# Window attention and edge search: work moved from VectorE to ScalarE and GpSimd, and merged instructions

## The edit

The upper bound that the norm's epsilon puts on 1/norm is taken by a minimum in the same VectorE instruction that multiplies queries and keys by it, in one instruction of 256 columns. ScalarE therefore takes the logarithm straight from the product's bank, with a tiny bias. ScalarE writes the two masked copies of the keys, with `kscale` as its scale. The second, 64-row transpose of the input rows is gone: ScalarE writes the one transpose twice, side by side. GpSimd subtracts the row maxima. The search compares all 7 columns of a strip in one instruction and sums them in a second one.

```diff
--- before.py
+++ after.py
@@ tiles @@
-        xT = [sb(f"xT{i}", [P, 192]) for i in range(2)]
+        xT = [sb(f"xT{i}", [P, 2, P]) for i in range(2)]
+        xT2 = [t[:, :, :].rearrange("p k c -> p (k c)") for t in xT]
-        nm = [sb(f"nm{i}", [P, 2 * P]) for i in range(2)]
-        qn = [sb(f"qn{i}", [P, P]) for i in range(2)]
+        qkn = [sb(f"qkn{i}", [P, 2 * P]) for i in range(2)]
@@ -472,7 +473,7 @@
                     if p.has(2):
                         p.wait("sq", 2)
-                        p.wait("nmax", 1)
+                        p.wait("rs", 1, 2, 1)
                         nc.tensor.matmul(p_n[:, 0:256], same_head[:, :], sq[p.slot(2)][:, :], start=True, stop=True).then_inc(S["norm"], 1)
                     if p.has(3):
@@ -502,18 +503,18 @@
                     if p.has(1):
                         r = p.slot(1)
-                        p.wait("qkn", 1)
-                        p.wait("logit", 0, 3, 1)
+                        p.wait("kn", 1)
+                        p.wait("logit", 0, 2, 1)
                         p.wait("x1", -4)
                         for w in range(2):
                             for g in range(GRP):
                                 rows = slice(32 * g, 32 * g + 32)
-                                mm = nc.tensor.matmul(p_s[64 * w:64 * w + 64, g, 0:P], qn[r][rows, 64 * w:64 * w + 64],
+                                mm = nc.tensor.matmul(p_s[64 * w:64 * w + 64, g, 0:P], qkn[r][rows, 64 * w:64 * w + 64],
                                                       kn[r][rows, w, :, :], start=True, stop=True)
                         mm.then_inc(S["scores"], 1)
                     if p.has(-3):
                         p.wait("oT", -3)
-                        p.wait("logit", 0, 3, 1)
+                        p.wait("logit", 0, 2, 1)
                         p.wait("x1", -4)
                         nc.tensor.matmul(p_proj, oT[p.slot(-3)][:, :], wproj[:, :], start=True, stop=True).then_inc(S["proj"], 1)
                     if p.has(-2):
@@ -528,8 +529,7 @@
                         p.wait("on", -1, 2)
                         p.wait("xT", 3)
                         p.wait("oT", -3)
-                        nc.tensor.transpose(p_xT[:, 0:P], xh[r][:, :], ident[:, :])
-                        nc.tensor.transpose(p_xT[:, P:192], xh[r][0:64, :], ident[0:64, 0:64]).then_inc(S["xTp"], 1)
+                        nc.tensor.transpose(p_xT, xh[r][:, :], ident[:, :]).then_inc(S["xTp"], 1)
                     if p.has(0):
                         p.wait("prob", 0)
@@ -547,6 +547,12 @@
                         p.wait("qk", 3)
                         p.wait("norm", 1)
                         nc.gpsimd.tensor_tensor(sq[r][:, :], qk[r][:, :], qk[r][:, :], ALU.mult).then_inc(S["sq"], 1)
+                    if p.has(0):
+                        q = p.slot(0)
+                        p.wait("logit", 0, 2)
+                        p.wait("prob", -2)
+                        top = mx[q][:, :].rearrange("p (h o) -> p h o", o=1).to_broadcast([P, HEADS, 64])
+                        nc.gpsimd.tensor_tensor(lm[q][:, :, :], lg[q][:, :, :], top, ALU.subtract).then_inc(S["lm"], 1)
                     at, j = (p.i, p.u // PPS), p.u % PPS
                     if 0 <= p.u < HALF and j < 3:
@@ -595,13 +601,13 @@
                         nc.scalar.activation(vb[64:128, :, :, 16:32], pv[64:128, ::-1, :, 16:32], ACT.Copy).then_inc(S["v"], 1)
                     if p.has(2):
                         r = p.slot(2)
-                        p.wait("nmax", 2)
-                        nc.scalar.activation(nl[r][:, :], nm[r][:, :], ACT.Ln).then_inc(S["rs"], 1)
+                        p.wait("norm", 2)
+                        nc.scalar.activation(nl[r][:, :], p_n[:, 0:256], ACT.Ln, bias=eps[:, 2:3]).then_inc(S["rs"], 1)
                         p.wait("rs", 2, 2, 1)
                         p.wait("qkn", 0)
                         nc.scalar.activation(rs[r][:, :], nl[r][:, :], ACT.Exp, scale=-0.5).then_inc(S["rs"], 1)
                     if p.has(0):
-                        p.wait("logit", 0, 3)
+                        p.wait("lm", 0)
                         p.wait("pTp", -2)
                         nc.scalar.activation(pr[p.slot(0)][:, :], lm[p.slot(0)][:, :, :].rearrange("p h k -> p (h k)"), ACT.Exp).then_inc(S["prob"], 1)
                     if p.has(-2):
@@ -612,11 +618,20 @@
                     if p.has(4):
                         p.wait("xTp", 4)
                         p.wait("qkvp", 2)
-                        nc.scalar.activation(xT[p.slot(4)][:, :], p_xT, ACT.Copy).then_inc(S["xT"], 1)
+                        twice = p_xT.rearrange("p (o c) -> p o c", o=1).to_broadcast([P, 2, P])
+                        nc.scalar.activation(xT[p.slot(4)][:, :, :], twice, ACT.Copy).then_inc(S["xT"], 1)
                     if p.has(0):
                         p.wait("pTp", 0)
                         p.wait("outp", -2)
                         nc.scalar.activation(pT[p.slot(0)][:, :, :], p_pT[:, :, :], ACT.Copy).then_inc(S["pT"], 1)
+                    if p.has(2):
+                        r = p.slot(2)
+                        p.wait("qkn", 2)
+                        p.wait("scores", 0)
+                        for e in range(2):
+                            ins = nc.scalar.activation(kn[r][:, :, e, :], qkn[r][:, P:2 * P].rearrange("p (w k) -> p w k", w=2),
+                                                       ACT.Copy, scale=kscale[:, 1 + e:2 + e])
+                        ins.then_inc(S["kn"], 1)
                     strip, s, j = p.strip(0)
                     if j == 2 and p.has(0) and p.has(PPS):
                         p.wait("xh", 4 - PPS)
@@ -694,16 +710,9 @@
                         bias = bm[:, bass.ds(last_row(v, strip) * 2 + int(j == PPS - 1), 1), :].rearrange("p o (g k) -> p (o g) k", g=GRP)
                         nc.vector.tensor_tensor(lg[q][:, :, :].rearrange("p (g e) k -> p g (e k)", g=GRP),
                                                 p_s[:, :, 0:P], bias, ALU.add).then_inc(S["logit"], 1)
-                    if p.has(2):
-                        p.wait("norm", 2)
-                        p.wait("rs", 0, 2)
-                        nc.vector.tensor_scalar(nm[p.slot(2)][:, :], p_n[:, 0:256], QK_EPS, None, ALU.max).then_inc(S["nmax"], 1)
-                    if p.has(0):
-                        p.wait("logit", 0, 3, 1)
+                    if p.has(0):
+                        p.wait("logit", 0, 2, 1)
                         nc.vector.tensor_reduce(mx[q][:, :], lg[q][:, :, :], AX_X, ALU.max).then_inc(S["logit"], 1)
-                        p.wait("logit", 0, 3, 2)
-                        top = mx[q][:, :].rearrange("p (h o) -> p h o", o=1).to_broadcast([P, HEADS, 64])
-                        nc.vector.tensor_tensor(lm[q][:, :, :], lg[q][:, :, :], top, ALU.subtract).then_inc(S["logit"], 1)
                     if p.has(-1):
                         r = p.slot(-1)
@@ -727,12 +736,8 @@
                         p.wait("rs", 2, 2)
                         p.wait("qk", 2)
                         p.wait("scores", 0)
-                        nc.vector.tensor_tensor(qn[r][:, :], qk[r][:, 0:P], rs[r][:, 0:P], ALU.mult)
-                        for e in range(2):
-                            ins = nc.vector.scalar_tensor_tensor(
-                                kn[r][:, :, e, :], qk[r][:, P:2 * P].rearrange("p (w k) -> p w k", w=2), kscale[:, 1 + e:2 + e],
-                                rs[r][:, P:2 * P].rearrange("p (w k) -> p w k", w=2), ALU.mult, ALU.mult)
-                        ins.then_inc(S["qkn"], 1)
+                        p.wait("kn", 0)
+                        nc.vector.scalar_tensor_tensor(qkn[r][:, :], rs[r][:, :], QK_EPS ** -0.5, qk[r][:, :], ALU.min, ALU.mult).then_inc(S["qkn"], 1)
                     if p.has(-3):
                         strip, s, j = p.strip(-3)
                         p.wait("proj", -3)
@@ -1542,49 +1547,56 @@
     def gather_blocks(self, pool, at, cols):
         s = at[1] % 2
-        self.wait(pool, "lv1", at, 4)
-        self.wait(pool, "lv2", at, 3, back=2)
+        self.wait(pool, "lv1", at, 5)
+        self.wait(pool, "lv2", at, 4, back=2)
         pool.sem_inc(self.S["passed"], 1)
         for j in cols:
             self.nc.gpsimd.indirect_dma_start(out=self.got1[s][:, j, :], out_offset=None, in_=self.blocks,
                                               in_offset=bass.IndirectOffsetOnAxis(ap=self.i1[s][:, j:j + 1], axis=0)).then_inc(self.S[f"block{s}"], 16)
-    def count(self, out, q, table):
-        for j in range(PPS):
-            t = table(j)
-            ins = self.nc.vector.tensor_scalar(self.junk[:, j, 0:t.shape[-1]], t, q[:, j:j + 1], None, ALU.is_lt, ALU.add, accum_out=out[:, j:j + 1])
-        return ins
+    def below(self, q, table):
+        n = table.shape[-1]
+        return self.nc.vector.tensor_tensor(self.junk[:, :, 0:n], table, q[:, :].rearrange("p (j o) -> p j o", o=1).to_broadcast([P, PPS, n]), ALU.is_lt)
+
```

(48 more changed lines are left out.)

## The program it belongs to

```python
def _l2norm(x, eps=1.55e-05):
    return x * jax.lax.rsqrt(jnp.maximum(jnp.sum(x * x, axis=-1, keepdims=True), eps))
...
q, k, v = (qkv[..., 0, :], qkv[..., 1, :], qkv[..., 2, :])
q = _l2norm(q) * jnp.exp(scale)
k = _l2norm(k)
attn = jnp.einsum('bnhqd,bnhkd->bnhqk', q, k)
...
attn = attn + bias + jnp.asarray(_SHIFT_MASK)
attn = jax.nn.softmax(attn, axis=-1)
out = jnp.einsum('bnhqk,bnhkd->bnhqd', attn, v)
```

## Where the time went without the edit

| what | before |
|---|---|
| time, median of 3 runs | 11895.97 us (11894.98 to 11912.09) |
| time of the profiled execution, its span | 11908.63 us, 11906.7 us |
| busy in the span: PE, VectorE, ScalarE, GpSimd | 5237.0, 5992.9, 3466.3, 6201.5 us |
| VectorE, 600 to 3600 us: busy | 2659.85 of 3000 us |
| bound on the norms, L700 | 415 ns each |
| query product L730; key products L732, a pair of them | 288 ns; 0.61 us together |
| one count, 64 or 128 elements, L1555 | 272 or 342 ns, and 82 or 83 ns for its accumulator |
| 896 elements on VectorE in one instruction, L669 | 1059 ns |
| ScalarE's copy to `xT`, 192 elements, L615 | 325 ns |
| four transposes of the probabilities on PE, L538, at two places | 1.11 us (at 1801.28), 0.66 us (at 1807.96) |

### One profiled run, no edit

The page is one execution under the profiler, slowest core; times in us unless marked ns, Lnnn a source line. Parts: engine busy times, 40 slices in busy tenths (PEclk is TensorE's granted clock), DMA queues, the critical chain, the costliest instruction groups (busy, mean ns, idle before and its releaser), DMA issues. The chain is left out here.

```text
span 11906.7 us, 134931 instructions
## 1 busy us (share of the span) xinstructions
PE 5237.0 (44%) x32541; PEld 3458.0 (29%) x32541; DVE 5992.9 (50%) x19017; ACT 3466.3 (29%) x8040; POOL 6201.5 (52%) x6287
## 2 busy tenths in 40 slices
PE   0114777888885999786323222232322222232000
PEld 0113666666664666554101111110111111011000
DVE  9997889898996555553212111111212121111588
ACT  0002555555552333333212111111211121121233
POOL 0001444444441111376777777777777777777676
PEclk9756888888886999887666666665666666566555
DMA  0001111111112111354222222222222222222365
GB/s 20 0 0 43 29 29 32 29 32 29 32 29 71 48 48 47 88 144 111 45 41 46 43 42 45 42 47 38 49 40 42 44 43 46 39 48 40 128 225 221
DMA packets 1329633, 658.98 MB, mean 55 GB/s; under 512 B 1058560, under 2 KB 1246574, under 8 KB 1324654
## 3 DMA queue, kind: packets, MB, share of 16 engines
q1 hardware_dynamic: 1146286, 576.49, 17.8%
q0 software_dynamic: 183104, 80.22, 6.3%
HBM read 344.86 MB, written 313.71 MB: 55 GB/s over the span
## 5 line engine op out<-in xcount | busy, mean ns | idle before, releaser
L1832 POOL DMA_INDIRECT gr_rec<-rec,gr_idx x4096 | 3984.4, 973 | 1546.7 <-issue 1209.8
L1857 PE MATMUL gr_p_h<-gr_tT,gr_w 128*128 128x512 f32 x1568 | 847.0, 694 | 3996.5 <-ACT gr_hT L1891 3964.5
L1976 DVE TENSOR_SCALAR gr_pen<-gr_same 128x64 f32<-128x64 f32 x64 | 12.5, 196 | 3486.8 <-DMA gr_rec<-rec,gr_idx 3486.8
L1857 PEld LDWEIGHTS gr_p_h<-gr_tT,gr_w 128*128 128x128 f32 x1568 | 346.7, 226 | 4477.8 <-ACT gr_hT L1891 4049.6
L549 POOL TENSOR_TENSOR at_sq<-at_qk 128x256 f32<-128x256 f32 x392 | 261.8, 668 | 2356.9 <-ACT at_qk L591 2355.8
L1904 ACT ACTIVATE gr_ee<-gr_dd 128x512 f32<-128x512 f32 x64 | 40.3, 629 | 3918.4 <-DVE gr_dd L1995 3918.4
L1862 PE MATMUL gr_p_y<-gr_hT,gr_w 128*128 128x512 f32 x1568 | 688.9, 592 | 0.0
L1956 DVE STREAM_TRANSPOSE gr_z<-gr_yb 128x2048 f32<-128x2048 f32 x98 | 226.5, 2311 | 894.9 <-ACT gr_yb L1896 862.0
L2131 POOL DMA_INDIRECT cb_a<-scan,cb_idx x392 | 508.9, 1298 | 141.5 <-issue 113.3
L1891 ACT ACTIVATE gr_hT<-gr_p_h,gr_b 128x512 f32<-128x512 f32 x784 | 518.0, 688 | 188.9 <-PE gr_p_h L1857 185.4
L1342 POOL DMA_INDIRECT adst<-co_rec,co_idx x448 | 424.1, 947 | 212.0 <-issue 146.3
(11 more groups left out here) (366 smaller groups left out, 14189.8 us busy)
## 6 DMA issues: line engine op xcount, KB each, us to landing
y<-gr_z SPq DMA_DIRECT2D x392, 256.0 KB, 5.2
cb_y<-y SPq DMA_DIRECT2D x28, 3584.0 KB, 13.2
gr_rec<-rec,gr_idx POOLq DMA_INDIRECT x4096, 2.4
scan<-gr_out SPq DMA_DIRECT2D x64, 768.0 KB, 3.5
at_xs<-in_x_win SPq DMA_DIRECT2D x56, 448.0 KB, 3.8
x<-at_x SPq DMA_DIRECT2D x56, 448.0 KB, 4.2
ff_x<-x SPq DMA_DIRECT2D x56, 448.0 KB, 3.3
x<-ff_x SPq DMA_DIRECT2D x784, 32.0 KB
```

The source lines that it names most:

```text
L1832: nc.gpsimd.indirect_dma_start(out=rec[s][:, j, :], out_offset=None, in_=rec_dram, in_offset=bass.IndirectOffsetOnAxis(ap=idx[s][:, j:j + ...
L1857: nc.tensor.matmul(p_h[m % 4][:, :], w1[:, P * m:P * (m + 1)], tT[b.k][:, :], start=True, stop=True).then_inc(S["hp"], 1)
```

## Measured

Faster: a run takes 1.7% less time than it did.

| | before | after |
|---|---|---|
| time, median of 8 runs | 11896.48 us (11883.58 to 11912.09) | 11689.35 us (11675.31 to 11706.61) |
| ratio, 95% interval | | 0.9826 (0.9815 to 0.9837) |
| pairs squared between 1500 and 2400 us | 136 | 149 |
| us per pair there (900 / pairs) | 6.62 | 6.04 |

The kernel is 207 us faster. All of it is attention: 0.58 us a pair times 392 is 227 us, and in the two profiles the stages behind it begin some 217 us earlier (the first gather of edge records starts at 5570.8 us before and at 5353.6 us after).

A forecast was written before the change was run, and what follows sets the result against it. Attention was to be bound by a ring of waits through four engines: 5.7 us at mixed clock, about 6.1 with uneven steps and the loop's turn. Saving 0.5 to 0.6 us times 392, about 215, gave 11,680 us (11,500 to 11,870).

The forecast's parts named there:

- A ring through four engines ends last: Attention: products, copies, square, subtraction, exponential and transposes wait on each other in a closed chain, about 6.1 us a pair.
- The length of the ring: Attention: one turn of the chain of waits takes about 5.2 us at full clock and 6.85 at half clock.
- VectorE falls to 4.1 us a pair and no longer bounds: Attention: VectorE's work drops from 5.9 to about 4.1 us a pair, so it stops setting the pace.
- Uneven steps and the loop's turn: Attention: these raise the time per pair from 5.7 us, the chain's turn at mixed clock, to about 6.1.
- the mixed ring: Attention: the chain's turn with some 30% at half clock, as a granted clock of 0.85 means, 5.7 us.
- ScalarE and GpSimd reach 4.5 us a pair each: Attention: ScalarE gains about 0.75 us, reaching some 4.5; GpSimd, with a subtraction estimated at 1.2, comes to about 4.5.
- The feared way to a slower end: Attention: PE, idle each turn, stays at half clock; about 7.0 us a turn, kernel about 12,050 us; slower overall 0.11.

## Afterwards

### Why the time fell, and where the prediction held

**The main cause.** VectorE had too much work in attention, and the merged product of queries and keys took it off. With that part alone (the bound inside the product, ScalarE writing the masked keys) the kernel took 11,692.4 us against 11,887.3, a gain of 195 us; the whole change gained 207. VectorE's work per pair of windows (its busy time from 1500 to 2400 us over the pairs squared there) fell from 5.93 to 5.28 us by it, and the time per pair from 6.62 to 6.04.

The same edit has a second effect: ScalarE's logarithm no longer waits for VectorE's bound. In that stretch of the kernel before it waited 78.8 us, and after the change not at all (before, then after):

```profile
L599 ACT ACTIVATE at_nl<-at_nm 128x256 f32<-128x256 f32 x135 | 56.2, 417 | 80.5 <-DVE at_nm L700 78.8
```

```profile
L605 ACT ACTIVATE at_nl<-at_p_n,at_eps 128x256 f32<-128x256 f32 x149 | 70.7, 474 | 3.8
```

The runs speak for the work rather than for the wait. In the changed kernel, 0.31 us more of VectorE's busy time a pair, from two more statistics instructions into a spare tile, cost 0.25 us a pair. Putting the bound and the separate products back, wait included (59.5 us), added 0.52 us of busy time and cost 0.34, no more for its size. The wait was not removed alone, and ScalarE had less to do with the products back.

**The rest of the change added up to about nothing.** Moving the subtraction of the row maxima to GpSimd cost time: with it back on VectorE and all else kept, the gain rose from 207 to 245 us. The doubled input rows and the merged counts give some 50 us on top of the merged product (245 against 195); they were not timed apart. What a part gives depends on what else is there: with the merged product alone undone, the other parts still gained 91 us, so the product gives 195 us alone and 116 put in last. That fits two limits, VectorE and a ring of waits, but was not isolated.

**The forecast time** was 11,680 us (11,500 to 11,870), and 11,689 was measured. It came from 6.1 us a pair, and 6.04 was seen. Not all of its steps held:

- *A ring through four engines ends last*, a chain of waits that closes on itself (PE's products, ScalarE's copies, GpSimd's square and then its subtraction, the exponential, PE's transposes). The ring is real, but it is a floor under the steps and not the whole pace. One turn is seen without a hole, 4.96 us; 31 of 148 steps from 1500 to 2400 us have that length within 0.04 us and none is shorter. With the subtraction off the ring 42 of 150 steps are under 4.90 us. With 0.43 us a pair taken off VectorE by another order instead, the shortest step stayed at 4.96 us and the pair took 6.00. But with GpSimd subtracting before it squares, the shortest step fell to 4.23 us and the time stayed (11,686 us).
- *The length of the ring*, 5.2 us at full clock: 0.24 too long, mostly since the subtraction, put at 1.25 us, took 1.07 with its handover (1823.74 to 1824.81). For a half-clock turn 6.85 us were forecast; the one from 1805.21 to 1812.37 us took 7.16, of which 0.66 was a wait of the subtraction for VectorE's maxima, so 6.5 of its own.
- *VectorE falls to 4.1 us a pair and no longer bounds* (its own terms give 4.0). This step failed. VectorE fell to 763.47 / 149 = 5.12 us, and it is still a limit in part of the steps: two more instructions on it, 0.41 us a pair by their length, cost 86 us, half of what they would on the only limit. Three terms were off. The scaling of the rows grew from 420 to 921 ns, which the forecast did not have at all; with the subtraction back on VectorE it was 369. The counts were to save 0.3 us a pair, and two of the three kinds saved 0.2 us a strip (7 pairs) each while the third lost as much. And whole durations were subtracted, where instructions in a row overlap by some 0.07 us each, so that taking one out saves less than its length: from start to next start (medians) the removed ones (subtraction, bound, query product, key products) took 1.67 us and the merged product 0.34, so 1.33 us net, where 1.60 was forecast.
- *Uneven steps and the loop's turn*, put at some 0.4 us a pair on top of the mixed ring: the ring needs about 5.0 us at full clock, and the difference to 6.04 is put down, by reading, to half-clock turns, to steps in which VectorE searches or takes statistics, and to the loop's turn, where VectorE waits up to 3.3 us for nothing the profile shows (once in 14 pairs). Mixed as the forecast did it, 4.96 and 6.5 us at the clock of 0.89 seen from 1500 to 2400 us give an estimate of 5.3 us, so this term would have been 0.7 and not 0.4. That the sum came out as forecast is partly luck: the ring was put too long, and what lies on top of it, VectorE's work above all, too small.
- *ScalarE and GpSimd reach 4.5 us a pair each*: ScalarE 639.47 / 149 = 4.29, GpSimd 561.96 / 149 = 3.77. GpSimd's terms add up to 3.9 (365.34 / 136 = 2.69 before, and 1.2).
- *The feared way to a slower end*, PE staying at half clock while it waits: the opposite came, a granted clock of 0.87 to 0.90 in the 300-us windows from 1200 to 3000 us, where it was 0.82 to 0.85.

What the counts did, in the timeline of the kernel before: the first of seven counts of 64 elements, and the read of the last accumulator.

```profile
1842.57 0.26 DVE L1555 TENSOR_SCALAR_CACHE_REDUCE es_junk<-es_got,es_q 128x64 f32<-128x64 f32 x1
...
1843.95 0.08 DVE L1555 DVE_READ_ACCUMULATOR es_junk<-es_got,es_q 128x1 f32 x1
```

And after, all seven in two instructions:

```profile
1840.77 0.61 DVE L1559 TENSOR_TENSOR es_junk<-es_got,es_q 128x448 f32<-128x448 f32 x1
1841.41 0.62 DVE L1562 TENSOR_REDUCE es_c<-es_junk 128x7 f32<-128x448 f32 x1
```

1.46 us against 1.26. One by one the counts start every 0.20 us, less than their 0.27, as each overlaps the next. With 128 elements a column the two instructions take about 1.09 us each and need 2.2 us, where the seven took 2.0 (1808.80 to 1810.75).

**What stays open.** Which of the doubled rows and the counts gives the 50 us was not run. How the time over the ring divides among half-clock turns, VectorE's long steps and the loop's turn was not isolated.

### What to carry to other kernels

Work taken off the busiest engine pays only until another limit is met, so write down the ring of waits that the new order makes, engine by engine, before moving more: here two of the five parts, which belong together, gave 195 us alone and all five 207. Moving an instruction to GpSimd can also have a price on VectorE (here 420 to 921 ns for the scaling of the rows), to be looked for in lines that the change does not touch. And take the saving of a removed instruction from the distance between starts of its neighbours, not from its own duration.

### What the runs showed of the hardware

VectorE's scaling of the rows, with one tensor as its input and all of its operands in SBUF, was held up by GpSimd's subtraction: it took 340 ns (median) before and 848 ns after, and in 139 of 149 pairs it ended 0.07 to 0.10 us after the subtraction. With the subtraction on VectorE it was 337 ns, and with VectorE's order changed so that the two mostly do not meet, 361 ns in the mean. The maxima, also from one tensor in SBUF, were not held: begun while GpSimd squared, they took 0.69 us, as they did alone. With the square right behind the subtraction, the two-tensor product of queries and keys was stretched too, from 421 to 673 ns. The Trainium skill, in "SBUF — State Buffer", section "Who interferes with whom", says that VectorE in a two-port mode, which `tensor_scalar` can enter, shares a port pair with GpSimd and that the second to issue waits until the first has ended; with two inputs in SBUF it contends with a GpSimd instruction that reads SBUF. The times agree (848 ns against 340 for the scaling, 673 against 421 for the product), though the trace does not name the mode.

GpSimd's subtraction of 512 elements took 1043 ns (median) where VectorE's took 692. The Trainium skill, in "GPSIMD Engine Reference", section "4.1 Engine selection", puts GpSimd at about twice VectorE's time for two inputs; here it was 1.5 times, and the measurement decides. The move's price was more than this ratio: the subtraction also stood in the ring and held VectorE up. The gain was 207 us with both, 233 with VectorE's order changed so that the hold is mostly avoided, and 245 with the subtraction back on VectorE.
